# Half of the offset convolution, its plan and six gathers of a deformable convolution moved into the last tile of the attention ahead of it

**Profiler page.** The page is one execution under the profiler, slowest core; times in us unless marked ns, Lnnn a source line. Parts: engine busy times, 40 slices in busy tenths (PEclk is TensorE's granted clock), DMA queues, the critical chain, the costliest instruction groups (busy, mean ns, idle before and its releaser), DMA issues. The chain is left out here.

```text
span 1753.8 us, 42590 instructions; the slowest of 8 cores (1729.3 to 1753.8 us)
## 1 busy us (share of the span) xinstructions
PE 1588.0 (91%) x17480; PEld 1396.6 (80%) x17480; DVE 1210.4 (69%) x1812; ACT 919.6 (52%) x2123; POOL 713.7 (41%) x315
## 2 busy tenths in 40 slices
PE   7996799999999999946999999999997999995677
PEld 6883588888888888834999999999996799882465
DVE  2337798888888888616876876786746776645575
ACT  4665245555555555544556556556566555552343
POOL 1002899888888898715121101101102311015550
PEclk9998799999999999986999999999999899996788
DMA  3336311111111111013910000001101303036992
GB/s 85 68 68 207 83 38 34 44 46 44 35 44 46 44 34 38 19 50 117 262 31 27 1 26 27 3 25 26 31 1 61 89 29 82 10 80 214 334 304 94
DMA packets 96706, 127.17 MB, mean 73 GB/s; under 512 B 19205, under 2 KB 78489, under 8 KB 96505
## 3 DMA queue, kind: packets, MB, share of 16 engines
q1 hardware_dynamic: 84617, 81.23, 16.9%
q0 software_dynamic: 11888, 43.13, 7.4%
HBM read 81.85 MB, written 42.47 MB: 71 GB/s over the span
## 5 line engine op out<-in xcount | busy, mean ns | idle before, releaser
L823 POOL TENSOR_TENSOR W_pool<-V,v 128x2048 f32<-128x2048 f32 x96 | 491.3, 5184 | 88.3 <-PE psum L556 58.9
L799 DVE TENSOR_TENSOR W<-V,psum 128x2048 f32<-128x2048 f32 x160 | 400.2, 2550 | 6.8 <-ACT v L679 6.5
L1081 PE MATMUL psum<-attention_V_hi,attention_e_hi 128*128 128x258 f32 x1024 | 293.8, 287 | 4.8 <-DVE layer_y L1218 4.0
L1085 PE MATMUL psum<-attention_V_hi,attention_e_lo 128*128 128x258 f32 x1024 | 290.0, 283 | 0.0
L1083 PE MATMUL psum<-attention_V_lo,attention_e_hi 128*128 128x256 f32 x1024 | 288.4, 282 | 0.0
L1261 DVE TENSOR_TENSOR attention_e_lo<-attention_e,attention_e_hi 128x512 fp32r<-128x512 f32 x256 | 186.0, 730 | 110.5 <-ACT attention_e_hi L1151 110.0
L1150 ACT ACTIVATE attention_e<-psum 128x512 f32<-128x512 f32 x256 | 153.0, 598 | 186.3 <-PE psum L1034 186.0
L1081 PEld LDWEIGHTS psum<-attention_V_hi,attention_e_hi 128*128 128x128 f32 x1024 | 194.5, 190 | 16.2 <-issue 6.0
L1083 PEld LDWEIGHTS psum<-attention_V_lo,attention_e_hi 128*128 128x128 f32 x1024 | 195.1, 191 | 9.8
L1085 PEld LDWEIGHTS psum<-attention_V_hi,attention_e_lo 128*128 128x128 f32 x1024 | 194.4, 190 | 0.0
L556 PE MATMUL psum<-W,att 128*32 128x256 f32 x2560 | 180.3, 402 | 5.0 <-DVE W L799 4.9
(11 more groups left out here) (250 smaller groups left out, 3224.1 us busy)
## 6 DMA issues: line engine op xcount, KB each, us to landing
corners_dram<-attention_zeros SPq DMA_DIRECT2D x20, 512.0 KB, 17.4
e_dram<-S SPq DMA_DIRECT2D x16, 512.0 KB
att<-e_dram SPq DMA_DIRECT2D x64, 128.0 KB, 2.8
x_dram<-layer_y SPq DMA_DIRECT2D x10, 512.0 KB, 5.1
x_in<-in_x_dram SPq DMA_DIRECT2D x32, 128.0 KB, 2.0
x_in<-in_x_dram SPq DMA_DIRECT2D x64, 64.0 KB, 2.9
x_row<-in_x_dram SPq DMA_DIRECT2D x32, 128.0 KB, 2.1
x_dram<-xn SPq DMA_DIRECT2D x32, 128.0 KB, 2.0
```

What stands on the lines that cost most here:

```text
L799: nc.vector.tensor_tensor(W[:, w % WS], V2[:, c * LC:(c + 1) * LC, :], psum[:, V1[s % 2], None, a * C:(a + 1) * C].broadcast_to([P, LC, C] ...
L823: nc.gpsimd.tensor_tensor(W_pool[:, w % WP], V2[:, c * LC:(c + 1) * LC, :], v1[:, s % 2, a, None, :].broadcast_to([P, LC, C]), ALU.mult).t ...
L1081: nc.tensor.matmul(psum[:, j, 0:C + 2], e_hi[:, k % RING, part], V_hi[:, k, :], start=first, stop=False)
L1085: m = nc.tensor.matmul(psum[:, j, 0:C + 2], e_lo[:, k % RING, part], V_hi[:, k, :], start=False, stop=final)
```

**Old kernel.**

| what | value |
|---|---|
| median of three runs | 1756.27 us |
| the profiled execution, timed | 1755.58 us |
| its span on the slowest core | 1753.8 us |
| spans of the 8 cores | 1729.3 to 1753.8 us |
| TensorE matmul busy | 1588.0 us (91%) |
| VectorE busy | 1210.4 us (69%) |
| ScalarE busy | 919.6 us (52%) |
| GpSimd busy | 713.7 us (41%) |
| moved by DMA | 127.17 MB |

**Reference program.**

```python
def _L2_conv_ref(x, Wq, bq, Wk, bk, Wv, bv, ...):
    q, k, v = ...                       # 1x1 convolutions with biases
    pos_scores = jnp.einsum('bnc,bmc->bnm', q, k) / scale
    pos_attn = jax.nn.softmax(pos_scores, axis=-1)
    pos_out = jnp.einsum('bnm,bmc->bnc', pos_attn, v).reshape(B, H, W, C)
    ...
    return x + pos_out + chan_out

def _L3_conv_ref(x, offset_w, dcn_w, gamma, beta, moving_mean, moving_var):
    off = _conv3x3_same(x, offset_w)    # 27 channels
    dy, dx, mask = off[..., :K], off[..., K:2 * K], jax.nn.sigmoid(off[..., 2 * K:])
    py, px = ii + ky + dy, jj + kx + dx # K = 9 taps
    y0, x0 = jnp.floor(py), jnp.floor(px)
    ...
    val = gather(y0i, x0i) * (wy0 * wx0)[..., None] + gather(y0i, x1i) * (wy0 * wx1)[..., None] \
        + gather(y1i, x0i) * (wy1 * wx0)[..., None] + gather(y1i, x1i) * (wy1 * wx1)[..., None]
    sampled = val * mask[..., None]
    out = jnp.einsum('bhwkc,kcf->bhwf', sampled, dcn_w.reshape(K, C, F))
    ...
    return jax.nn.relu(out * inv + shift)
```

**Modification.** The first half of the offset convolution and its plan run inside the second and third tile of the window attention. Rows are no longer loaded for it from DRAM: they are transposed from the layer's result in SBUF by matmuls with small selection matrices. A second corner table, `early`, holds the 15 rows that are known after two tiles; gathers of the first half read it, and the first six gathers are issued in the third tile, at most two open. The other 66 follow when the last product is done, at most four open, in a ring of 18. The second half of the convolution and its plan run beside the first taps. The mask is computed with Exp and a reciprocal in place of Sigmoid. The window of the first core of an image starts one row above it and that of the last three rows above its own. The block of its own is gone.

```diff
-HALO = 3
+HALO, FIRST_HALO = 3, 1
 WINDOW = OWN + 2 * HALO
 WINDOW_TILES = -(-WINDOW // TILE_ROWS)
 WINDOW_LAST = (WINDOW - (WINDOW_TILES - 1) * TILE_ROWS) * N // P
 assert WINDOW * N % P == 0
 EARLY_TILES = WINDOW_TILES - 1
+EARLY_ROWS = EARLY_TILES * TILE_ROWS - 1
...
-    return min(max((core % SHARE) * OWN - HALO, 0), N - WINDOW)
+    return (core % SHARE) * OWN - (HALO if core % SHARE else FIRST_HALO)
...
+    def early_pieces(t):
+        found = []
+        for h, dy, dx, row, j0, j1, x0, x1, col in pieces(t):
+            if row < EARLY_ROWS:
+                found.append((h, dy, dx, row, j0, j0 + min(j1 - j0, -(-(EARLY_ROWS - row) // 2)), x0, x1, col))
+        return found
+    def move(sp, table, found, y_slot, sem):
+        for h, dy, dx, row, j0, j1, x0, x1, col in found:
+            sp.dma_start(table[row:row + 2 * (j1 - j0) - 1:2, col:col + x1 - x0, 2 * dy + dx, :].rearrange("j x c -> x j c"),
+                         y_slot[h * N + x0:h * N + x1, j0:j1, :]).then_inc(sem, 16)
     def store(sp, t, y_slot, sem):
-        if x3 is not None:
-            sub = last_sub if t == last else SUB
-            sp.dma_start(x3[t * QT:t * QT + sub * P, :].rearrange("(j p) c -> p j c", p=P), y_slot[:, 0:sub]).then_inc(sem, 16)
-        if x3_early is not None and t < EARLY_TILES:
-            sp.dma_start(x3_early[t * QT:(t + 1) * QT, :].rearrange("(j p) c -> p j c", p=P), y_slot).then_inc(sem, 16)
-        if t != last:
-            store_corners(sp, t, y_slot, sem)
-    def store_corners(sp, t, y_slot, sem):
-        for h, dy, dx, row, j0, j1, x0, x1, col in pieces(t):
-            sp.dma_start(corners[row:row + 2 * (j1 - j0) - 1:2, col:col + x1 - x0, 2 * dy + dx, :].rearrange("j x c -> x j c"),
-                         y_slot[h * N + x0:h * N + x1, j0:j1, :]).then_inc(sem, 16)
-    store.count = lambda t: (x3 is not None) + (x3_early is not None and t < EARLY_TILES) + (0 if t == last else len(pieces(t)))
-    store.corners = store_corners
-    store.corner_count = lambda t: len(pieces(t))
+        move(sp, corners, pieces(t), y_slot, sem)
+    def store_early(sp, t, y_slot, sem):
+        move(sp, early, early_pieces(t), y_slot, sem)
...
+    MATRIX_AT = 29
+    ROWS_AT = {(1, 27): 0, (1, 29): 1, (1, 30): 2, (2, 5): 3, (2, 6): 4, (2, 19): 5, (2, 20): 6}
+    CONV_AT, CONV_COPY_AT, ADD_AT, MASK_AT = 8, 10, 11, 13
+    PLAN_AT = {12: 0, 14: 1, 16: 2, 18: 3, 19: 4}
...
+        pix = sb("pix", [P, 2 * TAPS, 4 * C])
+        blend, bT, y_own = sb("blend", [P, BLENDS, C]), sb("bT", [P, 2, KC, P]), sb("y_own", [P, 2, C])
+        ATTENDED = HW + COUNT * QT + MT * (C + 2) + MT * C
+        sb("behind", [P, ATTENDED - (2 * TAPS * 4 + BLENDS + 2 + 2) * C])
+        first_taps = [sb(f"first_tap{n}", [P, 4 * C])[:] for n in range(5)] + [x_in[:, 1].rearrange("p j c -> p (j c)")]
...
                     if t > 0:
+                        store.early(sp, t - 1, y[:, (t - 1) % 2], early_stored[t - 1])
                         store(sp, t - 1, y[:, (t - 1) % 2], stored[(t - 1) % 2])
                 sp.wait_ge(y_done, LAST * SUB + subs[LAST])
-                store(sp, LAST, y[:, LAST % 2], stored[LAST % 2])
+                store(sp, LAST, y[:, LAST % 2], corners_stored)
+                sampled.sync(sp)
...
+                    elif kind == "rows":
+                        (near, i), (far, j) = divmod(n, SUB), divmod(n + 1, SUB)
+                        pe.wait_ge(y_done, far * SUB + subs[far])
+                        pe.wait_ge(offsets.matrices_ready, 1)
+                        m = offsets.turn_rows(bank, n, y[:, near % 2, i], y[:, far % 2, j])
...
+                        if t == LAST and k == CONV_AT:
+                            offsets.convolve(pe, 0)
+                        if t == LAST and k == ADD_AT:
+                            offsets.add(pe, 0)
...
+                for what in last_rows:
+                    unit(what)
+                offsets.convolve(pe, 1)
+                pe.wait_ge(unit_free, len(unit_order))
+                pe.wait_ge(dcn.w_scaled, dcn.PIECES)
+                sampled.tensor(pe)
...
+                        if t == LAST and k == CONV_COPY_AT:
+                            offsets.convolved_copy(act, 0)
+                        if t == LAST and k == MASK_AT:
+                            offsets.mask_power(act, 0)
...
+                        if t == LAST and k in PLAN_AT:
+                            offsets.plan(dve, 0, PLAN_AT[k])
                 finish(LAST)
+                for what in last_rows:
+                    unit(what)
+                sampled.vector(dve)
...
-                pool.wait_ge(transposed, PROJ_PAIRS)
-                pool.wait_ge(indices_held, 1)
-                for t in range(LAST):
-                    pool.wait_ge(stored[t % 2], 16 * (stores_before[t] + store.count(t)))
-                for i in range(EARLY):
-                    nc.gpsimd.indirect_dma_start(early_rows(x_pairs, i), None, x3_early, bass.IndirectOffsetOnAxis(
-                        preload.early_index[:, i:i + 1], 0)).then_inc(early_loaded, 16)
-                pool.wait_ge(early_loaded, 16 * EARLY)
-TAPS = 9
-OFF = 3 * TAPS
-OQ = 32
-GROUPS = P // OQ
-OWN_TILES = OWN * N // P
-S2 = N + 2
-NEEDED = OWN + 2
-TWOS = NEEDED // PAIR
-SPANS = OWN // TILE_ROWS
-EARLY = (TILE_ROWS + 2) // PAIR
+                pool.wait_ge(offsets.planned, 1)
+                for t in range(EARLY_TILES):
+                    pool.wait_ge(early_stored[t], 16 * store.early_count(t))
+                for n in range(len(first_taps)):
+                    sampled.gather(pool, n)
...
+                pool.wait_ge(probs_free, COUNT * MT)
+                for n in range(len(first_taps), ALL_TAPS):
+                    if n == ALL_TAPS // 2:
+                        for u in range(2):
+                            pool.wait_ge(stored[u], 16 * store.count(u))
+                        pool.wait_ge(corners_stored, 16 * store.count(LAST))
+                        pool.wait_ge(offsets.planned, 2)
+                    sampled.gather(pool, n)
...
+    def turn_rows(self, bank, i, nearer, farther):
+        for k in range(KC):
+            out, cols = self.chip.psum[:, bank, k * P:(k + 1) * P], slice(k * P, (k + 1) * P)
+            self.nc.tensor.matmul(out, nearer[:, cols], self.turns[:, 1 if i == 0 else 0, :], start=True, stop=False)
+            m = self.nc.tensor.matmul(out, farther[:, cols], self.turns[:, 3 if i == TWOS - 1 else 2, :], start=False, stop=True)
+        return m
+    def rows_copy(self, bank, i):
+        return self.nc.vector.tensor_copy(self.xT[:, :, PAIR * i:PAIR * (i + 1), 1:N + 1],
+                                          self.chip.psum[:, bank, 0:C].rearrange("p (k y x) -> p k y x", k=KC, x=N))
...
+    def convolve(self, pe, s):
+        w, xT = self.constants.w, self.xT
+        pe.wait_ge(self.bordered, 2)
+        pe.wait_ge(self.rows_ready, (TILE_ROWS * (s + 1) + 2) // PAIR)
+        wait(pe, self.kept, s)
+        for n in range(TAPS * KC):
+            tap, k, q = n // KC, n % KC, n % GROUPS
+            y = TILE_ROWS * s + tap // 3
+            m = self.nc.tensor.matmul(self.chip.psum[q * OQ:(q + 1) * OQ, self.BANK, :], w[:, tap, k, :],
+                                      xT[:, k, y:y + TILE_ROWS, tap % 3:tap % 3 + N],
+                                      start=(n < GROUPS), stop=(n >= TAPS * KC - GROUPS), tile_position=(0, q * OQ))
+        m.then_inc(self.convolved, 1)
+    def convolved_copy(self, act, s):
+        act.wait_ge(self.convolved, s + 1)
+        wait(act, self.added, s)
+        self.nc.scalar.activation(self.oT[:], self.chip.psum[:, self.BANK, :], ACT.Copy).then_inc(self.oT_copied, 1)
+    def add(self, pe, s):
+        pe.wait_ge(self.oT_copied, s + 1)
+        for j in range(PER_SPAN):
+            m = self.nc.tensor.matmul(self.chip.psum[:, self.BANK, j * OQ:(j + 1) * OQ], self.oT[:, j * P:(j + 1) * P],
+                                      self.stack[:], start=True, stop=True)
+        m.then_inc(self.added, 1)
+    def mask_power(self, act, s):
+        span = slice(s * PER_SPAN, (s + 1) * PER_SPAN)
+        act.wait_ge(self.kept, s + 1)
+        self.nc.scalar.activation(self.mask[:, span], self.all[:, span, 2 * TAPS:OFF], ACT.Exp, scale=-1.0).then_inc(self.mask_raised, 1)
...
+    OPEN_EARLY, OPEN = 2, 4
+    COPY_BEFORE, ADD_AT, MASK_AT, PLAN_AFTER, COUNT_AT = 6, 1, 6, 9, 45
...
-    def gpsimd(pool):
-        pool.wait_ge(*window_done)
-        for s in range(OWN_TILES):
-            if planned and s % PER_SPAN == 0:
-                pool.wait_ge(planned, s // PER_SPAN + 1)
-            for t in range(TAPS):
-                wait(pool, blended, (s - PS) * TAPS + t + 1)
-                nc.gpsimd.indirect_dma_start(pix[:, s % PS, t, :], None, table, bass.IndirectOffsetOnAxis(
-                    place[:, s, t:t + 1], 0)).then_inc(gathered[s % PS][t], 16)
+    def gather(pool, n):
+        s, t = divmod(n, TAPS)
+        if n >= AHEAD + RING_TAPS:
```

(193 more changed lines are left out.)

354 lines of the change are left out of this document (163 added, 191 removed).

**Forecast.** TensorE bounds the second and third tile, transfers the gathers: window end near 1591, 66 gathers 108 us plus 5 us of stores to 1704, about 15 us of tail to 1719, 1721 us as timed; range 1702 to 1742 us.

**Effect.** New time over old: 0.985, so faster.

The changed kernel took 1732.56 and 1730.80 us; the kernel before took 1751.56, 1756.27, 1758.08 and 1778.73 us. The ratio is 0.985 with a 95% interval of 0.981 to 0.990, so about 26 us less. The forecast of 1721 us was 10 to 12 us too low, inside its range of 1702 to 1742 us. Four executions of the changed kernel were timed; in two the cores of one die or both ran at a lower clock throughout, and they are left out.

A forecast was written before the change was run, and what follows sets the result against it.

The forecast's parts named there:

- The window ends 14 us later: Second and third window tiles: added convolution 4.6 us, row turns 8.4 us, additions about 1 us; window ends near 1591.
- the turns of the rows: Before the window's end: a turn of two rows is eight TensorE passes, 1.2 us; seven turns take 8.4 us.
- 66 gathers at 1.63 us and 5 us for the corner stores, last issue near 1704: Sampling stage: 66 gathers start at once, take 108 us, plus about 5 us for corner stores running beside them.
- A tail of 15 us behind the last gather: After the last gather's issue: blending keeps up (1.44 against 1.63 us a tap), about 15 us remain instead of 39.7 us.
- The transfers are the limit, and with many gathers open the taps land in clumps: Sampling stage before: transfers near 320 GB/s are the limit; up to 18 open gathers land in clumps, four in order.
- Second convolution and second plan hidden behind the first blends: Start of the sampling stage: the second convolution and second plan are hidden behind the first blends.
- The other side, a landing so slow that a gather costs 2.3 us: Four open, sampling stage: landings take 9 us, 66 gathers end 40 us later, kernel about 1762 us; slower 0.04.

**Why the prediction was nearly right, and where it was not.**

The main cause of the 26 us: the sampling stage starts earlier, and on one die it no longer stands still. From the window's last row to the end the slowest cores need 140.3 us in place of 176.9 us; 13.5 us are given back by a window that ends later. Two parts are needed together. With the convolution's first half and its plan put back behind the window the kernel is 18 us slower (0.996 of before), 11 us of which are the six early gathers alone (0.992 with only them put back). With 18 gathers open in place of four it is about 20 us slower (1752.55 us as profiled), since on one die ScalarE then waits for up to 17 us at a time for a signal of TensorE that comes late, and the other engines stop behind it. With nine open, on another chip, one die again ends 19 to 29 us behind the other. The cap alone, in the old kernel, gives 11 us (0.994). The earlier start works on every core: on the die that never stopped, the time from the window's last row to the end fell from between 163.1 and 166.8 us to between 138.0 and 140.5 us.

- **The window ends 14 us later: held in sum.** It ended 13.5 us later. The tiles took 118.8 us in place of 106.7 to 108.7 us, 10 to 12 us more. Convolution and plan are 5.7 us of it, the turns of the rows and the rest about 5 us, where the forecast had 8.4 us for the turns alone. The convolution was 4.5 us on TensorE, as its row of before said. On the slowest cores another 3.4 us lie ahead of the first tile's last row; the sum had no term for them. The plan's small operations on VectorE between the tile's steps cost little: the 5.7 us less the convolution leave 1.2 us for them and the additions.
- **66 gathers at 1.63 us and 5 us for the corner stores, last issue near 1704: held within 3 us, in part by luck.** It was 1706.80. The gathers came at 1.81 us each, stores included, 117.5 us in place of 113 us. The price of 1.63 us was read on a core whose engines stopped again and again. Cores without such stops needed 1.43 to 1.49 us with up to 18 open, and 1.70 to 1.75 us with the cap of four in the old kernel. So the stops in the price stood in for the cost of the cap, which the forecast put at nothing.
- **A tail of 15 us behind the last gather: this step failed.** It was 23.9 us. The forecast gave no working for it. The sum needed 10.0 us to the last blend and 13.9 us behind it, for last products, output and store. The kernel before had this second part as well, 13.2 us of its 39.7 us. The tail is 8.9 us, and the last issue 2.8 us, of the 11.7 us by which the slowest core's end, 1730.7 us against 1719 us, was forecast too early.
- **The transfers are the limit, and with many gathers open the taps land in clumps: right on half the chip only.** On the slower die the long waits were no late taps. ScalarE's longest wait, 13.3 us, ended with a signal of TensorE that is recorded 11.8 us behind the transposes it stands for, with transfers running at 99.6%. On the other die the copies never waited for such a signal. There ScalarE waited for landings, at most 4.1 us at a time, and the stage was some 11 us shorter. The saving from the cap was put down to landing in order; what it saves is these stops. Without them it costs: the other die lost about 3 us with the cap alone.
- **Second convolution and second plan hidden behind the first blends: not shown.** ScalarE's copy waited 7.2 us for this convolution while the gathers went on, and no run measures the second half alone.
- **The other side, a landing so slow that a gather costs 2.3 us: did not come.** On the slowest core landings took 6.2 to 6.7 us in the median, and four open were enough for a mean of 310 GB/s.

Why TensorE's signals come late stays open, and so does whether TensorE itself is late or only its signals. Instructions that arrive late through busy DMA engines would be one reason. The Trainium skill, page "Runtime: NRT & Kernel Launch", section "Instruction fetch mechanics", says that a sequencer drives a DMA queue of its own to fetch the next block of instructions, and that this is mostly hidden. The traces speak against it for the longest stops: the core's instruction queues have no packet between 1618 and 1651 us in the kernel before (stop from 1621.8 to 1635.1), none between 1583 and 1626 us with 18 open (signal late until 1611.6), and none between 1587 and 1626 us with nine open (until 1614.0). The profiler's own recording is another possible reason, and no run tests it. In every trace, also with four open, one die's cores have only 53 to 68 of the 72 signals of the transposes on record and the other's have all 72. In the kernels with nine or 18 open it is the die that lags. On the chip where the changed kernel ran with 18 open, the kernels with four open have the gaps on that same die, and there they go with no loss of time. Busy DMA engines alone are not enough: on the die without stops the gathers held them 96.7% busy as well (core 4 before the change, 1590 to 1700 us). Which die it is goes with the chip: with 18 open it was die 1 and with nine open, on another chip, die 0, each time the same as for the kernel before there. In kernels with four open the dies' medians were at most 4.1 us apart in the executions compared.

**What to carry to other kernels.**

Look at every core before costing a stage: the slowest core's long waits may be none that the program has, and a "releaser" that nothing in the program waits for is the sign of it. Then look for the signal that the wait really ended with, and compare it with the end of the work it stands for. A price per gather that is read across such waits holds them too (1.63 us against 1.43 to 1.49 us without). A limit on open gathers costs little where blending is the last to finish (3 us here) and can take such stops away, and filling the DMA queues further gave nothing there. For the end of a kernel, split the tail at the last operation of each engine: the part behind the last blend hardly moved with the change (13.2 and 13.9 us).

**What was not expected of the hardware.**

- With nine or more gathers of 512 KB open, TensorE's signals were recorded late on the cores of one die: with nine and 18 open, the convolution's 11.3 to 18.1 us behind its end, against 0.01 to 0.02 us on the other die. ScalarE's copy followed it within 0.02 us. TensorE executed neighbouring transposes 2.2 to 2.9 us apart. With four open the longest such wait was 1.9 us, and the most on one core 6.1 us in all; most cores had none.
- With nine open the stops were as long as with 18.
- Four open gathers kept a mean of 305 to 314 GB/s on the eight cores (1600 to 1700 us), against 325 to 332 GB/s on the die without stops in the kernel before with up to 18 open (1598 to 1690 us).
